# Negative maxima in two steps, a reordered load queue and new instruction orders in an 8-core transformer kernel

**Trace summary.** One profiled execution on the slowest core, in us unless ns is written; L12 is line 12 of the kernel. 1 busy time (PEld: TensorE's weight loads), 2 busy tenths in 40 slices (PEclk: granted clock), 3 DMA queues, 4 the chain that ended last, 5 costly groups with the idle time before them and its releaser, 6 DMA issues.

```text
span 160.7 us, 4415 instructions; the slowest of 8 cores (158.0 to 160.7 us)
## 1 busy us (share of the span) xinstructions
PE 142.6 (89%) x1655; PEld 105.2 (65%) x1658; DVE 114.4 (71%) x274; ACT 113.5 (71%) x218; POOL 92.0 (57%) x167
## 2 busy tenths in 40 slices
PE   6069696898988999999999989999999999999983
PEld 1044262765734746585976667776788999999972
DVE  5189666588877989879987579686487688864421
ACT  3236939898499967487679699884778868828520
POOL 7209643098578575549421757567464785367570
PEclk9999959999999999999999999999999999999999
DMA  6899999991684750000099300000000000000000
GB/s 70 235 352 338 280 315 260 327 375 56 167 229 142 179 215 0 0 4 0 0 291 273 160 4 4 0 4 0 6 4 0 0 6 4 0 33 6 33 33 33
DMA packets 6804, 17.83 MB, mean 111 GB/s; under 512 B 1984, under 2 KB 3392, under 8 KB 6016
## 3 DMA queue, kind: packets, MB, share of 16 engines
q1 hardware_dynamic: 6784, 17.56, 36.4%
HBM read 17.00 MB, written 0.52 MB: 109 GB/s over the span
## 4 chain that ended last, share of the span: by engine, by line
PE 60%; ACT 14%; DMA 13%; DVE 5%; issue 4%; SPq 1%; POOL 1%; DVEq 0%; ACTq 0%; POOLq 0%
PE bank L1376 9%; PE bank L1419 9%; DMA arena<-in_w2T 9%; PE bank L1317 7%; PE bank L1009 5%; PE bank L1146 4%; DMA xs<-in_x 4%; PE bank L1301 3%; ACT wgv L697 2%; PE bank L1252 2%; PE bank L1147 2%; PE bank L991 2%; ACT arena L744 2%; PE bank L1204 2%; PE bank L1398 2%
## 5 line engine op out<-in xcount | busy, mean ns | idle before, releaser
L213 POOL TENSOR_TENSOR arena<-arena,half 128x1 f32<-128x1 f32 x16 | 9.9, 619 | 19.6 <-DVE arena L202 19.5
L1376 PE MATMUL bank<-arena,w1T 128*128 128x128 f16 x264 | 16.4, 219 | 0.0
L1376 PEld LDWEIGHTS bank<-arena,w1T 128*128 128x128 f16 x264 | 15.2, 98 | 0.6 <-issue 0.5
L1419 PE MATMUL bank<-w2T,arena 128*128 128x256 f16 x132 | 15.6, 272 | 0.0
L631 POOL TENSOR_TENSOR arena<-arena 128x512 f16<-128x512 f32 (+1 forms) x12 | 12.0, 1015 | 5.6 <-ACT arena L914 5.6
L1568 DVE TENSOR_REDUCE arena<-bank 128x8 f32<-128x512 f32 x16 | 10.7, 687 | 4.4 <-PE bank L1054 4.2
L1419 PEld LDWEIGHTS bank<-w2T,arena 128*128 128x128 f16 x132 | 12.8, 98 | 1.4
L639 POOL TENSOR_TENSOR arena<-arena 128x512 f16<-128x512 f32 x8 | 8.7, 1096 | 7.8 <-ACT arena L866 7.8
L902 ACT ACTIVATE arena<-bank,late 128x128 f32<-128x128 f32 x44 | 12.3, 375 | 0.5 <-PE bank L1376 0.5
L1204 PE MATMUL bank<-arena,wA 128*128 128x128 f16 x192 | 12.4, 220 | 0.3 <-DVE arena L1694 0.3
L1204 PEld LDWEIGHTS bank<-arena,wA 128*128 128x128 f16 x192 | 11.2, 98 | 0.6 <-issue 0.4
(11 more groups left out here) (206 smaller groups left out, 390.6 us busy)
## 6 DMA issues: line engine op xcount, KB each, us to landing
arena<-in_w SPq DMA_DIRECT2D x3, 1024.0 KB, 11.6
arena<-in_Wq SPq DMA_DIRECT2D x4, 512.0 KB, 6.3
arena<-in_Wo SPq DMA_DIRECT2D x4, 512.0 KB, 7.4
arena<-in_Cq SPq DMA_DIRECT2D x4, 384.0 KB, 5.1
arena<-in_w1T SPq DMA_DIRECT2D x1, 1408.0 KB, 8.9
arena<-in_w2T SPq DMA_DIRECT2D x1, 1408.0 KB, 13.7
halves<-in_halves SPq DMA_DIRECT2D x1, 1280.0 KB, 14.5
arena<-in_Dq SPq DMA_DIRECT2D x4, 192.0 KB, 4.3
```

The costliest lines, as they stand in the source:

```text
L213: g.tensor_tensor(ln.rs[:, p, :], ln.ve[:, p, :], half[:, :], ALU.pow).then_inc(ln.rstd, 1)
L1376: last = pe.matmul(bank[HID4[(p + c) % 2]][:, (j - j0) * P:(j - j0 + 1) * P], w1T[:, wp, k, j * P:(j + 1) * P], xT4[:, p, xp, k, :], start ...
L1419: last = pe.matmul(bank[6][:, 0:D], hs[:, p, hp, j * P:(j + 1) * P], w2T[:, wp, j, :], start=False, stop=(j == EB - 1 and n == 2))
```

**Old kernel.**

| | before |
|---|---|
| time, median of 3 runs | 162.29 us (161.79 to 163.08) |
| the profiled execution's own time | 162.51 us |
| its span on the slowest core (core 0) | 160.7 us |
| spans of the 8 cores | 158.0 to 160.7 us |
| TensorE products (PE) | 142.6 us, 89% of the span |
| VectorE (DVE) | 114.4 us, 71% |
| ScalarE (ACT) | 113.5 us, 71% |
| GpSimd (POOL) | 92.0 us, 57% |
| DMA queue of all loads | 17.56 MB, 36.4% |
| granted TensorE clock, core 0 | 0.988 of full speed |

**Computes.**

```python
x = x + tanh(g_xattn[0]) * attn0(layernorm(x), ctx, ctx)   # 32 query heads, 8 key heads of 8
x = x + tanh(g_ffn[0])   * bitffn(layernorm(x), ...)       # ternary weights, 8-bit rows
x = x + tanh(g_xattn[1]) * attn1(layernorm(x), ctx, ...)   # latent attention, 16 heads, rope keys
x = x + tanh(g_ffn[1])   * moe(layernorm(x), ...)          # 8 experts of 176, top 2

# attn0
scores  = einsum('bkgsd,bktd->bkgst', qh, kh) / sqrt(8)
weights = softmax(scores)
out     = einsum('bkgst,bktd->bkgsd', weights, vh)
```

**Change tried.**

1. `a_nmax` writes the 256 negative maxima once, in the first block; a new stage `a_nspread` on VectorE copies them to the other three, and `a_scores` waits for the copy.
2. The loads get an order table of their own. Tiles 0, 1 and 2 with 3 of x come first (before: tile 0 alone, then the small constants and both halves of the keys, then tiles 1 to 3 in one load). Each group of head weights is split into two entries.
3. `keep_warm` is issued 36 times (before 24): 17 times ahead of the first transpose (before 6).
4. Semaphores are merged (`a_rec` into `a_att`, `b2_joined` into `b2_done`), and the first memset of `init` is a stage of its own.
5. The order tables of all five engines are new. In them the first two tiles are transposed one directly after the other, and the last `b_product` stands behind the first `l_query` (before: ahead of it).

```diff
-                a.activation(qM[96:112, p].rearrange("p b h g n -> p (b h) (g n)"),
-                             bank[3][0:16, 0:2 * P].unsqueeze(1).broadcast_to([16, 4, 2 * P]),
+                a.activation(qM[96:112, p, 0, 0].rearrange("p g n -> p (g n)"), bank[3][0:16, 0:2 * P],
                              ACT.Copy, scale=-1.0 / (S_Q * S_K)).then_inc(a_nm, 1)
...
+            def a_nspread(t, p):
+
+                v.wait_ge(a_nm, t + 1)
+                blocks = qM[96:112, p].rearrange("p b h g n -> p (b h) (g n)")
+                v.tensor_copy(blocks[:, 1:4], blocks[:, 0:1].broadcast_to([16, 3, 2 * P])).then_inc(a_nx, 1)
...
-                        pe.wait_ge(a_nm, t + 1)
+                        pe.wait_ge(a_nx, t + 1)
...
+            in_order(
+                (rows_in, (0, 1, 2)),
+                (keys_in, (3, 6)),
+                (early_in, (4,)),
+                (weights_in, (5, 8, 9)),
+                (context_in, (7,)),
+                (head_query, (10, 13, 17, 22)),
+                (head_out, (11, 14, 20, 23)),
+                (late_in, (12,)),
+                (halves_in, (15,)),
+                (tables_in, (16,)),
+                (bias_in, (18,)),
+                (rope_keys, (19,)),
+                (rope_swapped, (21,)),
+                (expert_weights, (24, 25)),
+                (results, (26, 27, 28, 29)))
...
-                (keep_warm, (0, 1, 2, 3, 4, 5, 7, 8, 9, 12, 13, 16, 17, 18, 19, 22, 23, 24, 25, 26, 33, 44, 45, 49)),
-                (a_trans, (6, 21, 36, 51)),
+                (keep_warm, (0, 1, 2, 3, 4, 5, 6, 7, 8, 9, 10, 11, 12, 13, 14, 15, 16, 19, 20, 21, 24, 25, 26, 31, 32, 33, 35, 38, 39, 40, 44, 45, 49, 50, 55, 56)),
+                (a_trans, (17, 18, 47, 59)),
...
-                (b_product, (65, 84, 102, 125)),
+                (b_product, (77, 102, 119, 138)),
...
-                (l_query(0), (127, 136, 143, 154)),
+                (l_query(0), (137, 145, 154, 167)),
...
-                (sums1, (1, 7, 8, 12)),
+                (sums1, (2, 5, 8, 9)),
...
-                (a_max(0), (15, 25, 31, 44)),
+                (a_max(0), (20, 25, 34, 45)),
+                (a_nspread, (24, 33, 46, 56)),
```

More of the change, by code:

```diff
@@ L231, in normalise @@
             return f
[L236 to L237 removed]
+        ld_early, ld_tables, ld_late, ld_halves, ld_ctx, ld_kT, ld_kTs, ld_w1, ld_bias = (sem(f"ld_{n}") for n in (
+            "early", "tables", "late", "halves", "ctx", "kT", "kTs", "w1", "bias"))
         warm_done, init_done, tanh_done, gate_done, g_done = sem("warm_done"), sem("init_done"), sem("tanh_done"), sem("gate_done"), sem("g_done")
[L239 removed]
+        k_hi, k_lo, w_hi, w_lo, b2_done = (sem(n) for n in ("k_hi", "k_lo", "w_hi", "w_lo", "b2_done"))
         q_abs, q_sum, q_gam, q_rg, q_r1, q_bf, q_bias = (
@@ L243, in build @@
         ld_w0 = [sem(f"ld_w0{k}") for k in range(3)]
+        ld_x = [sem(f"ld_x{n}") for n in range(3)]
         ld_keys = [sem(f"ld_keys{n}") for n in range(2)]
@@ L384, in _, with rows_in, early_in, keys_in @@
         def _(sp):
-            def head_weights(g):
-                p = g % 2
+            def rows_in(n, p):
+                part = slice(n, n + 1) if n < 2 else slice(2, TILES)
+                sp.dma_start(xs[:, part, :], d["x"][:, part]).then_inc(ld_x[n], 16)
+            def early_in():
+                sp.dma_start(early[:, :], d["early"]).then_inc(ld_early, 16)
+            def keys_in(n, p):
+                sp.dma_start(keysf[0:96, bass.ts(n, 4)], d["keys"][:, bass.ts(n, 4)]).then_inc(ld_keys[n], 16)
+            def context_in():
+                sp.dma_start(ctx2[:, :, :], d["ctx"]).then_inc(ld_ctx, 16)
+            def weights_in(k, p):
+                sp.dma_start(wraw[:, k], d["w0"][k]).then_inc(ld_w0[k], 16)
+            def head_query(g, p):
                 if g >= 2:
@@ L426, in _, with tables_in, rope_keys, rope_swapped @@
-            for t in range(TILES):
+            def tables_in():
+                sp.dma_start(tables[:, :], d["tables"]).then_inc(ld_tables, 16)
+            def rope_keys():
+                sp.dma_start(kT[:, :, :], d["kT"]).then_inc(ld_kT, 16)
+            def rope_swapped():
+                sp.dma_start(kTs[:, :, :], d["kTs"]).then_inc(ld_kTs, 16)
+            def late_in():
+                sp.dma_start(late[:, :], d["late"]).then_inc(ld_late, 16)
+            def halves_in():
+                sp.dma_start(halves[:, :], d["halves"]).then_inc(ld_halves, 16)
@@ new lines, in bias_in, with expert_weights @@
+            def bias_in():
+                sp.wait_ge(q_bias, 10)
+                for row, part in enumerate((0, 1, 2, 0, 1, 0)):
+                    sp.dma_start(bgv[row:row + 1, :].rearrange("o (r n) -> o r n", r=16), bpart[:, part, :]).then_inc(ld_bias, 16)
+            def expert_weights(k, p):
+                sp.wait_ge(m_bh, GROUPS)
+                sp.wait_ge(m_bl, GROUPS)
+                if k == 0:
+                    sp.dma_start(w1f, d["w1T"]).then_inc(ld_w1, 16)
+                else:
+                    sp.dma_start(w2f, d["w2T"]).then_inc(ld_w1, 16)
@@ L650, in _ @@
             in_order(
[L651 to L655, removed]
-                (zero_values, (8,)),
[L657 to L676, removed]
+                (bias_zero, (0,)),
+                (zero_blocks, (1, 16, 33, 48)),
+                (zero_corners, (2, 5)),
+                (rstd(g, ln1), (3, 4, 7, 11)),
+                (a_qnlow, (6, 12, 13)),
+                (zero_values, (8,)),
+                (a_values, (9, 10, 19, 21)),
+                (a_keys_late, (14, 15)),
+                (bias_scale, (17,)),
+                (bias_parts, (18, 22, 23)),
+                (rstd(g, ln2), (20, 27, 31, 34)),
+                (f_rparts, (24, 30, 35, 40)),
+                (f_xbias, (25, 29, 42, 47)),
+                (b2_scale, (26,)),
+                (b2_parts, (28, 43, 68)),
+                (l_keys, (32, 37, 38)),
+                (f_round, (36, 39, 45, 49)),
+                (rstd(g, ln3), (41, 44, 52, 53)),
+                (l_values, (50, 46, 51)),
+                (l_plow(0), (54, 57, 61, 65)),
+                (l_plow(1), (55, 58, 62, 66)),
+                (router_weights, (56,)),
+                (l_clow(0), (59, 63, 70, 72)),
+                (l_clow(1), (60, 64, 71, 73)),
+                (rstd(g, ln4), (67, 69, 74, 77)),
+                (e_comb, (75, 76, 81, 85)),
                 (e_low(0), (78, 82, 86, 89)),
@@ L961, in _ @@
-                (e_high(0), (143, 151, 158, 164)),
-                (e_high(1), (144, 152, 159, 165)),
-                (e_high(2), (146, 155, 163, 166)))
+                (normalise(a, ln1, a_qh), (0, 1, 8, 9)),
+                (k_high, (2, 6)),
+                (a_qevac, (3, 4)),
+                (absolute_sum, (5, 12, 17)),
+                (a_nmax, (7, 15, 27, 35)),
+                (a_exps(0), (10, 19, 30, 40)),
+                (a_exps(1), (11, 20, 31, 43)),
+                (gates, (13,)),
@@ new lines, in _ @@
+                (a_exps(2), (14, 22, 36, 45)),
+                (a_exps(3), (16, 23, 37, 47)),
+                (a_oevac, (18, 32, 41, 49)),
+                (u_out, (21, 34, 53, 67)),
+                (v_out, (24, 38, 55, 70)),
+                (ternary_out, (25, 28, 39)),
+                (wa_high, (26, 42, 58, 72)),
+                (wb_high, (29, 48, 62, 78)),
+                (normalise(a, ln2, f_tr), (33, 46, 52, 57)),
+                (f_xevac, (44, 54, 61, 69)),
+                (f_silu(0), (50, 56, 63, 74)),
@@ new lines, in _ @@
+                (f_silu(1), (51, 59, 64, 75)),
+                (f_hevac, (60, 68, 79, 82)),
+                (l_keys_high, (65, 66)),
+                (normalise(a, ln3, l_tr), (71, 76, 85, 91)),
+                (l_tevac, (73, 80, 89, 94)),
+                (l_qevac(0), (77, 83, 92, 103)),
+                (l_qevac(1), (81, 87, 97, 108)),
+                (l_values_high, (84, 88)),
+                (l_nmax, (86, 95, 100, 112)),
+                (l_exps(0), (90, 98, 104, 115)),
+                (l_exps(1), (93, 102, 110, 116)),
@@ new lines, in _ @@
+                (w1_high, (96, 99)),
+                (l_revac(0), (101, 109, 117, 120)),
+                (l_chigh(0), (105, 113, 121, 126)),
+                (l_revac(1), (106, 111, 119, 123)),
+                (l_chigh(1), (107, 114, 125, 129)),
+                (normalise(a, ln4, e_tr), (118, 124, 135, 144)),
+                (e_tevac, (122, 128, 138, 147)),
+                (e_silu(0), (127, 139, 148, 157)),
+                (w2_high, (130, 134)),
+                (e_silu(1), (131, 140, 149, 158)),
@@ L965, in _ @@
+                (e_tanh, (132, 136, 151, 153)),
+                (e_silu(2), (133, 142, 152, 164)),
+                (e_ctev, (137, 143, 156, 161)),
+                (e_high(0), (141, 150, 159, 163)),
+                (e_high(1), (145, 154, 160, 165)),
+                (e_high(2), (146, 155, 162, 166)))
         @block.tensor
@@ new lines, in _ @@
```

(116 more changed lines are left out.)

200 lines of the change are left out of this document (17 added, 183 removed).

**Predicted.** It took a latency chain to bound the kernel at first and TensorE from about 50 us on. Its terms summed as 162.3 - 2.5 (start) + 0.2 (experts' weights) = 160.0 us, range 157.0 to 162.8 us.

**After the run.** Faster: a run takes 0.75% less time than it did.

| | before | after |
|---|---|---|
| time, median of 19 runs | 162.29 us (161.26 to 163.29) | 161.02 us (159.88 to 162.28) |
| ratio of after to before | | 0.9925, 95% interval 0.990 to 0.9949 |
| span of the slowest core, median over runs | 160.4 us | 158.2 us |
| time less the slowest span, median over runs | 1.8 us | 3.0 us |
| the profiled execution's own time | 162.51 us | 162.28 us |

Runs in which the cores of a die were slowed together are left out of all times, and the profiled execution of after is one of its slower ones (162.28 us). The spans of before over many runs are those timed beside the experiments. The time fell by 0.75%. The span fell by 1.4%: about half of what the cores gained is lost outside their spans, where no view of one core shows it.

A forecast was written before the change was run, and what follows sets the result against it.

The forecast's parts named there:

- The start: First attention: x loaded first and both tiles transposed together bring tile 1 3 us earlier, less 0.5 us for later keys and constants.
- the forecast's 19.07 us: Start of tile 1's maxima in the kernel before, after VectorE had stood idle for 1.53 us.
- The two-step write of the maxima: Maxima: ScalarE's 1.01 us write becomes about 0.39 us, VectorE's copy at most 0.5 us; latency stays about 1.0 us, nothing on the path.
- the claim that ScalarE's time and VectorE's are both off the later path: Maxima, over four tiles: ScalarE gets back 2.5 us and VectorE takes on up to 2 us, neither on the later path.
- The idle products: Eleven of twelve new ones stand ahead of the first transpose, where TensorE waits anyway: 0.
- The late orders: Experts' weights: last group's product some 1.4 us later ahead of their 13.75 us load; half charged, less what new orders mend: 0.2 us.
- The strongest way to the other side: Experts' load lands 2 us later behind the last group's product, ScalarE blocked at its queue's head; start given back, 163.5 us.

**Why the prediction was right in direction and too large in size.**

The forecast was 160.0 us, 2.3 us less; measured were 161.0 us, 1.3 us less, inside the stated range. The main cause of the gain is the new order of the first attention together with x loaded first: the last maximum of the first attention moved from 42.4 to 38.1 us, and neither change does that alone. With the old order of loads under the new orders it was at 41.0 us, and the kernel took 165.2 us; with the new loads under the old orders it was at 42.7 us. Of the 4.3 us, eleven idle products ahead of the first transpose account for 1.0 us and the two-step write for 0.5 us, by the same event in the kernels without them; that leaves an estimated 2.7 us for orders and loads, if the parts add up. Only 1.3 us reached the time, because the new order of the second attention gave back about 1.4 us of span, and a longer instruction program added 1.2 us outside the cores' spans.

**The start, forecast as 2.5 us less.** The forecast had tile 1's maxima begin 3 us earlier and took back 0.5 us for the keys and constants that now load behind x. The mechanism was right, and both sizes were off. Tile 1's maxima began at 16.5 us instead of 18.5 us, 2.0 us earlier; the forecast's 19.07 us was read on the latest core. The loads behind x cost more: in the kernel before with only the new loads the constants landed at 7.8 us instead of 4.0 us, the first transpose began at 9.9 us instead of 8.3 us and the first pass of scores at 12.0 us instead of 10.7 us; in the changed kernel that pass began at 12.1 us. More than half of the 4.3 us was made further on, by the last tile's maxima. That the 2.7 us left at the last maximum are near the forecast's 2.5 us is luck, as neither term came out as it was put. At the end of the first feed-forward block the changed kernel is 3.4 us ahead; there the two-step write accounts for 1.2 us and the early idle products for 1.0 us, which leaves 1.2 us. That orders and loads only work as a pair is shown from both sides up to the last maximum: under the old loads VectorE waited 4.6 us for x instead of 2.0 us, and under the old orders the new loads won nothing. The whole time of that second kernel, 175.2 us, tells nothing on x: the rope keys' load was issued 25 us later than its old user needs it, and GpSimd stood for 13.2 us.

**The two-step write of the maxima, forecast as nothing on the path.** The durations were right (0.37 + 0.55 us against 1.01 us), the conclusion was not. With the one-step write put back the kernel took 161.9 us instead of 161.0 us, and its slowest span was 0.9 us longer. The step that failed is the claim that ScalarE's time and VectorE's are both off the later path: ScalarE also evacuates the weight products between 30 and 40 us, and with the one-step write TensorE's idle time there grew from 0.9 to 1.8 us, as one wait for ScalarE came to 0.91 us where the changed kernel has 0.26 us.

**The idle products, forecast as 0 because they stand where TensorE waits.** They have two effects of about the same size, so the net was near zero for a reason that the forecast did not have. Eleven of them ahead of the first transpose bring TensorE to its upper level before the work begins: without them the first eight transposes took 1.01 us instead of 0.61 us and the slowest span was 1.05 us longer. Those are the two levels of 1.2 and 2.4 GHz. In that kernel six idle products ran at the lower level, TensorE then did nothing for 1.7 to 2.8 us, and on seven of eight cores the transposes were at the lower level too. The Trainium skill's page "TensorE: Matmul & The Clock Gate", in its Part 1 on the clock gate, gives 1.2 GHz as the level of an idle array, with 426.7 ns from start to start of products of 512 columns there and 215.7 ns at 2.4 GHz. This case's trace agrees: the first six idle products took 2.74 us, 0.46 us each, and the eleven that follow in the changed kernel 0.23 us each. The later idle products hold the level as well: without the last 12 of the 36, seven of eight cores show a granted clock of 0.83 between 20 and 30 us instead of 1.00, and the last maximum came 0.5 us later. Against all this stands the program's length. With 36 idle products TensorE reads a 14th block of instructions after the end of the span on six of eight cores, and the time exceeds the slowest span by 3.0 us. Without the last 12 of them no core does, and the excess is 1.85 us; the time is 160.1 us in seven runs with a slowest span of 158.3 us (158.2 us with all 36), and 160.7 us with 158.9 us when two slower runs are counted. Without the eleven early ones no core does either, and the excess is 1.8 us. So the length of the changed kernel's program decides it; with eleven more idle products the kernel before, at 35, showed neither the block nor the excess, and gained nothing (162.0 us against 162.2 us). That the read itself is what is waited for is inferred from where it lies. The Trainium skill's page "Runtime: NRT & Kernel Launch", section "Instruction fetch mechanics", says that instructions are refilled in blocks of 16 KiB and that crossing a boundary is mostly hidden. The size agrees with the 16,384 bytes in the trace; if the read is what is waited for, this last block is not hidden, by 1.1 us.

**The late orders, forecast as 0.2 us lost.** This is the term that was mis-sized most. The forecast looked at the experts' load, and that went well: issued 3.2 us earlier, it left the chain. It did not look at the second attention's own order. With all work after 78 us in the order of before the changed kernel took 158.95 us, 2.1 us less than with the new late order; 1.4 us of that is span, and its lead over the kernel before stayed at 3.4 us to the end instead of falling to 2.1 us. TensorE, called bound from 50 us on, was idle 1.9 us of two stretches (90 to 100 and 110 to 120 us), where the old order leaves 0.4 us. But that kernel is idle more at 78 to 80 us, where its two orders meet, so idle time explains 0.5 us of the 1.4 us; where the rest goes, and which single move costs most, stays open.

The strongest way to the other side, ScalarE blocked by a late experts' load, did not happen: the load ended at about 87 us in the slowest core's trace and the first read of it stood at 89 us, and on none of the eight cores was ScalarE idle ahead of that read. The 163.5 us put on it do not follow from the forecast's terms: giving back all of the start makes 162.5 us.

**What to carry to other kernels.**

Follow a lead through the whole kernel: read the same event in both traces at five or six places, over all cores, and take the last call of a stage and not the first where its place in the order has moved, as a gain at the start says little of the end where every engine works in a fixed order, and a new order has to be judged stage by stage. Compare the measured time with the slowest span as well as the spans with each other; when they part, look past the span's end, and count instructions. Idle products paid here ahead of the first real work (1.05 us of span) and held the clock further on, but in the old order the same eleven gained nothing, and one block of instructions too many cost about as much as they brought: try them by number and by place.

**What the runs showed of the hardware that was not expected.**

- TensorE's level is seen in the durations and not always in the granted clock column: the same eight transposes took 1.01 us behind six idle products and a gap of 2.8 us, and 0.61 us behind seventeen idle products, in a stretch where the column shows 1.00 in both kernels.
- TensorE can stop in mid-group with no engine to wait for. In the changed kernel three of eight cores stood 0.78, 1.56 and 1.33 us inside a group of 24 products near 84 us. On these cores a block of instructions was read from 82.0 to 83.1 us on, for 0.95 to 1.33 us, and each stop ended 1.1 to 1.3 us after the read, while the experts' weights (2.8 MB) were coming in. Core 5 of the changed kernel:

```profile
81.78 1.37 PE L1258 MATMUL bank<-arena,wA 128*128 128x128 f16 x21 [0.45 <-issue]
84.70 0.50 PE L1258 MATMUL bank<-arena,wA 128*128 128x128 f16 x3 [1.56 <-issue]
```

These are the three cores with the longest spans (157.7, 158.9 and 158.5 us; the others 155.8 to 157.5 us). With the late order of before no core has such a stop, and the eight spans lie within 1.3 us instead of 3.1 us; but with the one-step write, or without the early or the later idle products, no core has one either, and those kernels keep the new late order. Other cores read a block in the same stretch and did not stop. That the read causes the stop, and that load and read hinder each other, was not tested.
- A copy of 16 rows x 768 columns of f16 took 0.55 us on VectorE, and ScalarE's write of 16 rows 1.01 us for 1024 and 0.37 us for 256 columns. ScalarE's write of 128 rows x 256 columns took 0.39 us, so few rows save next to nothing there.
